# Variance of the output projection by ScalarE squares and a POOL scale, and an earlier first search

### What does this kernel compute?

```python
x = x + layernorm(gated_conv(layernorm(x)))      # x: 8 x 512 x 256, float32
x = x + layernorm(moe(layernorm(x)))

def gated_conv(x):     # z = w_in x + b_in, two halves, causal depthwise conv of 64 taps
    cat = concat(ca * sigmoid(cb), cb * sigmoid(ca))
    return w_out @ cat + b_out                    # 512 -> 256

def moe(h):            # 16 experts, each takes its 64 best tokens of a sequence
    logits = silu(h @ router_w1) @ router_w2
    p = softmax(logits over the 512 tokens)
    weights, tokens = top_k(p, 64)
    out = (silu(h[tokens] @ w1) * (h[tokens] @ w2)) @ w3
    return scatter_add(tokens, weights * out)
```

### Which lines change?

The variance of y is now the mean of its squares: ScalarE squares each tile of 128 x 256 and accumulates the row sums, POOL scales by 1/256 and adds epsilon, then takes the power -0.5 as before. The statistics of y leave DVE. In the last four gate steps DVE makes three steps of the first search instead of one, one of them ahead of the residual; in the drain the remaining steps and `activate_router` stand in another order.

```diff
@@ POOL
+        def scalars_y(u, s):
+            pool.wait_ge(y_squared, u + 1)
+            pool.tensor_scalar(vare[0][s][:, 0:ST], ssq[s][:, :], 1.0 / D, EPS, ALU.mult, ALU.add).then_inc(y_vare, 1)
+            pool.wait_ge(y_vare, u + 1)
+            pool.tensor_tensor(rstd[0][s][:, 0:ST], vare[0][s][:, 0:ST], mhalf[:, 0:ST], ALU.pow).then_inc(y_rstd, 1)
...
-                scalars(0, n % 2, ST, n - 2, y_stats, y_rstd)
+                scalars_y(n - 2, n % 2)
@@ ACT
+        def square_y(u, s):
+            act.wait_ge(y_out, u + 1)
+            if u >= 1:
+                act.wait_ge(y_squared, u)
+            if u >= 2:
+                act.wait_ge(y_vare, u - 1)
+            for i in range(ST):
+                op = act.activation(y_square[:, i, :], ybuf[s][:, i, :], ACT.Square, accum_out=ssq[s][:, i:i + 1])
+            op.then_inc(y_squared, 1)
...
+            if _on(n, 2):
+                square_y(n - 2, n % 2)
             if _on(n, 3):
                 norm_h(n - 3, (n - 3) % 2)
...
+        square_y(NS - 2, 0)
         norm_h(NS - 3, 1)
         router_sigmoid(NS - 4)
         keep_hT(NS - 3)
+        square_y(NS - 1, 1)
         router_sigmoid(NS - 3)
         norm_h(NS - 2, 0)
@@ DVE
-            if _on(n, 2):
-                stats_y(n - 2, n % 2)
             if _on(n, 0):
                 gates(n, n % 2, 0)
-            if _on(n, 2):
-                moments(ST, 0, n % 2, n - 2, y_bn, y_stats)
-                terms(ST, 0, n % 2, n - 2, y_stats)
-            if _on(n, 0):
                 gates(n, n % 2, 1)
+            if n >= NS - LAST_STAGE:
+                search(0, SEARCH_STEP * (n - (NS - LAST_STAGE)), SEARCH_STEP * (n - (NS - LAST_STAGE)) + 1)
             if _on(n, 2):
                 add_residual(n - 2, n % 2)
                 partial_x1(n - 2, n % 2)
@@
             if n >= NS - LAST_STAGE:
-                search(0, n - (NS - LAST_STAGE), n - (NS - LAST_STAGE) + 1)
+                search(0, SEARCH_STEP * (n - (NS - LAST_STAGE)) + 1, SEARCH_STEP * (n + 1 - (NS - LAST_STAGE)))
...
         def drain():
             bias_y(NS - 2, 0)
             shift_of_h(NS - 3, 1)
-            stats_y(NS - 2, 0)
-            stats_done(NS - 2, 0)
-            search(0, 4, 6)
+            search(0, 12, 14)
             add_residual(NS - 2, 0)
             partial_x1(NS - 2, 0)
-            stats_done(NS - 2, 1)
+            stats_done(NS - 2)
             bias_y(NS - 1, 1)
             shift_of_h(NS - 2, 0)
-            stats_y(NS - 1, 1)
-            stats_done(NS - 1, 0)
             activate_router(NS - 4)
-            search(0, 6, 7)
+            search(0, 14, 15)
             add_residual(NS - 1, 1)
             partial_x1(NS - 1, 1)
-            stats_done(NS - 1, 1)
+            stats_done(NS - 1)
             activate_router(NS - 3)
-            search(0, 7, 8)
+            search(0, 15, 16)
             shift_of_h(NS - 1, 1)
             activate_router(NS - 2)
-            search(0, 8, 17)
+            search(0, 16, SEARCH)
             activate_router(NS - 1)
-            search(0, 17, SEARCH)
```

More of the change, by code:

```diff
@@ L135, in sandwich_kernel @@
     nmr = [sb(f"nmr{s}", [P, ST]) for s in range(2)]
+    ssq = [sb(f"ssq{s}", [P, ST]) for s in range(2)]
     idx = sb("idx", [P, 2, CAP], U32)
@@ L183, in sandwich_kernel @@
     r_act = late(STOK)
+    y_square = late(ST * D).rearrange("p (i d) -> p i d", d=D)
     L1 = pick[:, 0:T]
@@ L258, in sandwich_kernel @@
     gate_ready = sem("gate_ready")
-    o_ready = sem("o_ready"); y_out = sem("y_out"); y_bn = sem("y_bn"); y_stats = sem("y_stats"); y_rstd = sem("y_rstd")
+    o_ready = sem("o_ready"); y_out = sem("y_out"); y_squared = sem("y_squared"); y_vare = sem("y_vare"); y_rstd = sem("y_rstd")
     xres_loaded = [sem(f"xres_loaded{s}") for s in range(2)]
@@ L510, in drain @@
             _hold(pool, x1_ready, NS - 3, pool_passed)
-            scalars(0, 0, ST, NS - 2, y_stats, y_rstd)
+            scalars_y(NS - 2, 0)
             _hold(pool, h_ready, NS - 3, pool_passed)
@@ L514, in drain @@
             _hold(pool, x1_ready, NS - 2, pool_passed)
-            scalars(0, 1, ST, NS - 1, y_stats, y_rstd)
+            scalars_y(NS - 1, 1)
             _hold(pool, h_ready, NS - 2, pool_passed)
@@ L1311, in bias_y @@
                               bout_sb[:, :].unsqueeze(1).to_broadcast([P, ST, D]), ALU.add).then_inc(y_out, 1)
-        def stats_y(u, s):
-            dve.wait_ge(y_out, u + 1)
-            partial(lambda i: ybuf[s][:, i, :], ST, 0, s, y_bn)
         def add_residual(u, s):
@@ L1364, in _ @@
         SEARCH = 3 * CAP // 8 - 1
+        SEARCH_STEP = 3
         def gate_step(n):
@@ L1386, in gate_step, with stats_done @@
             if n >= NS - LAST_STAGE:
-                search(0, n - (NS - LAST_STAGE), n - (NS - LAST_STAGE) + 1)
+                search(0, SEARCH_STEP * (n - (NS - LAST_STAGE)) + 1, SEARCH_STEP * (n + 1 - (NS - LAST_STAGE)))
             if _on(n, 4):
                 activate_router(n - 4)
-        def stats_done(u, k):
-            moments(ST, k, u % 2, u, (y_bn, x1_bn)[k], (y_stats, x1_stats)[k])
-            terms(ST, k, u % 2, u, (y_stats, x1_stats)[k])
+        def stats_done(u):
+            moments(ST, 1, u % 2, u, x1_bn, x1_stats)
+            terms(ST, 1, u % 2, u, x1_stats)
         def drain():
```

### What does the profiler show before the change?

The page is one execution under the profiler, slowest core; times in us unless marked ns, Lnnn a source line. Parts: engine busy times, 40 slices in busy tenths (PEclk is TensorE's granted clock), DMA queues, the critical chain, the costliest instruction groups (busy, mean ns, idle before and its releaser), DMA issues.

```text
span 582.5 us, 10773 instructions
## 1 busy us (share of the span) xinstructions
PE 517.6 (89%) x3699; PEld 461.0 (79%) x3699; DVE 365.5 (63%) x825; ACT 295.2 (51%) x504; POOL 256.6 (44%) x239
## 2 busy tenths in 40 slices
PE   7999999999999996769999999999999999999100
PEld 6788899988788875658988899988899988899100
DVE  5987535349899997845665445665445664453384
ACT  3555544444455533415565555465655565643074
POOL 1334000002122121646177666677666676533676
PEclk9999999999999999899999999999999999999755
DMA  8407867522433436216376555676555675422775
GB/s 242 132 26 173 214 219 220 156 74 94 127 125 121 133 126 224 67 47 206 111 180 156 104 130 163 170 180 141 111 134 163 171 179 125 93 25 31 187 241 203
DMA packets 64643, 83.33 MB, mean 143 GB/s; under 512 B 9824, under 2 KB 51680, under 8 KB 63584
## 3 DMA queue, kind: packets, MB, share of 16 engines
q1 hardware_dynamic: 51648, 65.30, 36.1%
q0 software_dynamic: 12288, 16.79, 16.5%
q10 hardware_dynamic: 672, 0.79, 0.4%
HBM read 60.44 MB, written 21.36 MB: 140 GB/s over the span
## 4 chain that ended last, share of the span: by engine, by line
PE 67%; issue 13%; DVE 9%; POOL 5%; ACT 2%; DMA 2%; POOLq 0%; ACTq 0%; DVEq 0%
PE ps L612 51%; PE ps L722 10%; POOL rstd L479 4%; PE ps L858 2%; DMA ffn_sum<-yrow,rowT 1%; DVE bn L1177 1%; DVE fin_bn L1540 1%; DVE fin_scal L1550 1%; DVE idx L1358 1%; PE ps L622 1%; DVE zw L1356 1%; PE ps L635 1%; DVE zw L1361 1%; DVE stage L1556 1%; PE ps L757 1%
## 5 line engine op out<-in xcount | busy, mean ns | idle before, releaser
L1504 DVE TENSOR_TENSOR hid<-ps,silu 128x512 f32<-128x512 f32 x64 | 44.3, 692 | 111.0 <-PE ps L612 98.2
L479 POOL TENSOR_TENSOR rstd<-vare,mhalf 128x2 f32<-128x2 f32 (+1 forms) x40 | 30.4, 760 | 187.4 <-DVE vare L1190 187.4
L612 PE MATMUL ps<-rT_hi,w_hi 128*128 128x512 f32 (+1 forms) x264 | 101.6, 385 | 0.8 <-DVE rT_lo L1495 0.7
L612 PE MATMUL ps<-rT_lo,w_hi 128*128 128x512 f32 (+1 forms) x264 | 101.2, 383 | 0.0
L612 PE MATMUL ps<-rT_hi,w_lo 128*128 128x512 f32 (+1 forms) x264 | 101.1, 383 | 0.0
L558 POOL DMA_INDIRECT ffn_sum<-yrow,sidx x48 | 78.0, 1626 | 46.8 <-ACT yrow L1121 39.5
L612 PE MATMUL ps<-w_hi,hid_hi 128*128 128x256 f32 x256 | 73.6, 288 | 0.0
L612 PE MATMUL ps<-w_hi,hid_lo 128*128 128x256 f32 x256 | 72.5, 283 | 0.0
L612 PE MATMUL ps<-w_lo,hid_hi 128*128 128x256 f32 x256 | 72.5, 283 | 0.0
L1107 ACT ACTIVATE silu<-ps 128x512 f32<-128x512 f32 x64 | 38.2, 598 | 50.2 <-PE ps L612 50.1
L550 POOL DMA_INDIRECT stage<-ffn_tokens,gidx x48 | 53.8, 1120 | 21.1 <-issue 11.0
(11 more groups left out here) (160 smaller groups left out, 973.7 us busy)
## 6 DMA issues: line engine op xcount, KB each, us to landing
stage<-in_L_ffn_w SPq DMA_DIRECT2D x48, 512.0 KB, 5.2
x_region<-hankel_rows SPq DMA_DIRECT2D x16, 512.0 KB, 4.3
x_region<-in_L_attn_x SPq DMA_DIRECT2D x8, 512.0 KB, 4.7
x_region<-hankel_rows SPq DMA_DIRECT2D x32, 128.0 KB, 4.5
zw<-in_L_attn_x SPq DMA_DIRECT2D x16, 256.0 KB, 2.7
ffn_sum<-zeros SPq DMA_DIRECT2D x16, 256.0 KB, 2.5
ffn_tokens<-zw SPq DMA_DIRECT2D x16, 256.0 KB, 2.2
stage<-ffn_sum SPq DMA_DIRECT2D x8, 512.0 KB, 5.7
```

The source lines that it names most:

```text
L479: pool.tensor_tensor(rstd[k][s][:, 0:n], vare[k][s][:, 0:n], mhalf[:, 0:n], ALU.pow).then_inc(rstd_done, 1)
L612: op = pe.matmul(o, a, m, start=n == 0, stop=n == len(todo) - 1)
L1504: dve.tensor_tensor(hid[f % 2][:, :], ps[:, 3 + 2 * (f % 2), :], silu[f % 2][:, :], ALU.mult).then_inc(hid_ready, 1)
```

### What were the times without the change?

| | us |
|---|---|
| median of 3 runs | 586.83 (584.5 to 588.36) |
| profiled execution, its time | 584.32 |
| profiled execution, span | 582.5 |
| PE busy | 517.6 (89%) |
| DVE busy | 365.5 (63%) |
| ACT busy | 295.2 (51%) |
| POOL busy | 256.6 (44%) |

### What did the forecast say?

VectorE and TensorE were taken to bound the steady stretch together. Units without search -1, late units +2, drain chain -0.7 and search tail -1.9 summed to about -1.6 us, giving 585.2 us, range 581 to 590.

### Did it help?

Faster: a run takes 1.1% less time than it did.

The changed kernel takes 580.15 us (median of 10 runs, 578.05 to 581.81) against 585.87 us of the kernel before measured beside it: the ratio is 0.9889, with a 95% interval of 0.9857 to 0.9921. That is about 1.1% faster, where 585.2 us was forecast and 581 was the lower end of the range. The forecast was worked out from the 586.83 us of three runs of the kernel before, so 0.96 us of the distance of 5.05 us comes from that starting point and 4.1 us from the sum. The profiled executions have spans of 582.5 and 576.3 us, 6.2 us apart.

What follows compares the result with a forecast made beforehand.

Steps and rivals of the forecast that it cites:

- the length of the way to rstd: From bias_y's end to y's rstd: 2.8 us against 2.7 before, so DVE idles for what it saved and the residual starts unchanged.
- -1 and +2: Gate stage: eleven units without search gain about 1 us in all; the last four lose about 2 us to added search steps.
- The four late units: Last four units: two more search steps of 0.46 us behind an unmoved residual, about +0.5 us each, +2 in all.
- The filling of the pipeline: Start of the gate stage: counted among eleven units without search, gaining about 0.1 us each because PE has hardly anything to give.
- The steady units: Units without search: about 0.1 us gained each, as PE idles for only 0.22 us per unit.
- 1.9 us by search steps moved into idle time: Between last router product and second search: six search steps move into idle time, a route of about 1.25 us remains; 1.9 gained.
- The rival by which squares, scale and hand-overs take 3.4 us: Every residual starts 0.6 us late, sixteen units cost about 8 us, ending near 595; chance of over 1% slower 0.08.
- The other 0.7 us of the drain: Drain: unit 12's activate_router no longer stands behind unit 15's statistics, so the chain through L784 starts about 0.7 us earlier.

### Why was the prediction wrong?

**What happened.** In the changed kernel rstd of y arrives 1.99 us after `bias_y` ends instead of 2.70, and DVE, rid of 1.17 us of statistics per unit, is there to use it at once. So the residual starts 0.7 us sooner after `bias_y`, and the units get shorter where PE leaves room. The gate stage is cut here into the filling of the pipeline (`bias_y` of unit 0 to that of unit 4), the steady units (4 to 10), the late units with search steps (10 to 14) and the drain up to the second search. The change took 3.5 us off between `bias_y` of unit 0 and that of unit 14 (87.89 to 84.38). The drain took another 2.57 us off, mostly because DVE no longer has six search steps to make behind the last router product. The second search starts 6.4 us earlier in the trace, and the measured medians differ by 5.7 us (585.87 to 580.15, ratio 0.9889, interval 0.9857 to 0.9921).

**That it needs both** is shown by two runs. With one more power of 0.70 us on POOL, so that rstd took 2.67 us again while DVE stayed free, the steady units went back from 6.22 to 6.32 us, the length before the change, and the kernel took 583.37 us. With the statistics kept on DVE, unused, while rstd stayed early, DVE came to the residual 0.6 us after rstd was ready, the kernel took 585.07 us, and the ratio to before was 0.9997 (0.9979 to 1.0015).

**The step that failed: the length of the way to rstd.** The prediction put the time from the end of `bias_y` to rstd at 2.8 us, from two squares with their reads at 1.4, a scale on POOL at 0.5, the power at 0.70 and hand-overs. It concluded that DVE would idle for all that it saved and that "the residual starts when it did". Measured in a steady unit: squares and reads 0.92, since a square (0.40 to 0.42) is shorter than assumed and overlaps the read of 0.19; the scale 0.19; the power 0.69; hand-overs 0.19. DVE's gates and shift fill 1.63 us of this way, not 1.9. The residual started 0.7 us earlier relative to `bias_y`.

With the way at 2.67 us the total came close to the forecast: ratio 0.9962 (0.9934 to 0.9990), about 2.2 us below before, where 1.6 was forecast. The terms agree only in part. In that trace the filling was 0.6 us shorter than before the change, the steady units not at all and the late units 1.24 us longer, together +0.6 us where -1 and +2 were forecast. Its drain holds a fall of the clock and can't be compared with the forecast.

**What the wrong term did, stretch by stretch.**
- The four late units were to cost 2 us more for their added search steps. They took 0.58 us less than before: 24.97 us instead of 25.55. One step fits between the gates and the arrival of rstd; the two others take up DVE's wait of 0.88 us for PE, of which 0.42 us or nothing is left before `bias_y`. With the squares but without the added steps these units took 24.15 us, so the steps cost 0.8 us. With the way lengthened to 2.67 us they took 6.70 us each, 1.24 us more in all than before the change, and with the statistics still on DVE 2.1 us more.
- The filling of the pipeline was not treated by itself; its units were counted at 0.1 us each like the steady ones. It gave 2.30 us (24.40 to 22.10). There PE was busy for 22.1 of 24.4 us before the change and is busy for 21.8 of 22.1 now, so it had 2.3 us to give. This is the second fault. The 1.34 us of PE's idle time that the prediction spread over six units, as 0.22 us each, all lay in the filling, with which its window began.
- The steady units gave 0.10 us each (6.32 to 6.22), as forecast. That PE stops them there was shown by taking 0.43 us of PE work from each: the changed kernel's fell by 0.45 us, those of the kernel before by only 0.21.

**What was right.** In the drain, 1.9 us by search steps moved into idle time: the second search now follows the last router product after 1.23 us instead of 3.11, and it does so too where only the search is dealt out anew and y's statistics stay on DVE. But this isn't a gain that stands by itself: the new deal without the squares, the statistics still on DVE, took 586.75 us, ratio 1.0024 (0.9994 to 1.0054), because the late units grew to 6.91 us each; the squares with the search dealt out as before took 582.19 us, ratio 0.9946. The rival by which squares, scale and hand-overs take 3.4 us and make the kernel slower did not occur.

**Right in size, not by the path forecast.** The other 0.7 us of the drain was to come from the router product of unit 12, which no longer stands behind the statistics of unit 15. Measured from `bias_y` of unit 14, the last router product did come 0.69 us sooner (19.47 to 18.78 us). But DVE's multiplication ahead of unit 12's product came 1.41 us sooner (7.28 to 5.87), and the one for unit 13 came 0.16 us later (10.35 to 10.51): on ACT the squares of unit 15 stand behind a router sigmoid and a copy, and DVE waits 1.65 us for rstd before its residual. The chain that ends last runs through that residual now, so that the two sizes agree is luck.

**What stays open.** Unit 0 starts 0.34 us earlier in the trace of the changed kernel than before. This is no gain of the change: with less PE work from the router on, and the same instructions up to that point, unit 0 starts at 130.03 again instead of 129.69. Only one execution of each kernel has a trace, so how often the clock falls in the drain was not seen. Nor does the clock explain the whole spread of the changed kernel: two of its executions at a mean granted clock of 0.963 to 0.964 took 578.05 and 581.63 us.

### What carries over to other kernels?

When work moves to another engine, price the way of the result link by link, each from the row of the nearest shape and operand kind, and compare it with the time at which the consumer can come for it: the later of the two counts, so the gain is lost if either stays long. Then do the sum separately for the filling, the steady part, the units with extra work and the drain; a limit that holds in the steady part may have room in the others. Steps moved into a loop from its tail are cheap only if the loop's engine has been given room first: here two more steps cost 0.52 us per unit without room and 0.20 with it.

### What did the runs show of the hardware that was not expected?

- **TensorE's clock fell in the drain of some kernels and not of others that do the same work there.** In the changed kernel it was 1.00; with a part of the router product left out of units 0 to 11, which leaves the drain's work as it was, it was 0.50 for a stretch of 6 us, which is 1.2 GHz instead of 2.4. There the four matmuls of the router's first product took 1.91 us instead of 1.03, and the drain 2.8 us more (22.80 instead of 20.01). The page "TensorE: Matmul & The Clock Gate" of the Trainium skill (Part 1) names half and full rate as the only two states; this trace's 0.50 and 1.00 agree. The traces with a fall are those of four kernels: less PE work in the changed kernel, the squares alone, the longer way to rstd and the unused statistics. How busy PE was just before doesn't tell them apart. Ahead of the fall with less PE work it had been busy for 3.06 of 6 us; in the kernel before it was busy for less, at 1.00 throughout:

```profile
224.00:230.00 6.00, 2.68 (x16) 2.04 (x16) 4.73 (x19) 2.33 (x5) 1.39 (x2) 1.00 0.59 208
```

With the squares alone and the search dealt out as before, the fall comes at the same place of the order, behind a wait of 1.45 us that the changed kernel has as well (223.45):

```profile
219.77 0.71 PE L792 MATMUL ps<-zw,rw_pad 128*128 128x128 f32 x4 [0.53 <-DVE zw L1359]
220.32 1.03 PE L784 MATMUL ps<-zw,rw_sb 128*128 128x256 f32 x4
222.80 0.66 PE L776 MATMUL ps<-ident,zw 128*128 128x128 f32 x4 [1.45 <-ACT zw L1039]
224.41 1.22 PE L792 MATMUL ps<-zw,rw_pad 128*128 128x128 f32 x4 [0.96 <-DVE zw L1359]
225.42 1.91 PE L784 MATMUL ps<-zw,rw_sb 128*128 128x256 f32 x4
```

- **A scale of 128x2 on POOL takes 0.19 us and a power of the same shape 0.70.** The price of a small POOL instruction depends on its operation far more than the prediction allowed.
- **PE's busy share hid a loss.** Both kernels show PE busy for the whole of six steady units, 37.94 and 37.31 us, for the same work. The difference of 1.7% most likely lies in pauses that the rows count as busy, as the ends of matmuls are modelled; that was not shown. The distance between two occurrences of the same instruction shows the loss.
